# Ranking a mixture-of-experts router with the eight-largest instructions, with one kept copy of the rows and no hardware loop in attention

## The diff under test

Logits of a row are sorted by `v.max`, the experts of the two largest found by `v.max_index`, in place of the comparisons, and the sorted logits are kept for the weights. x is loaded once, into a ring of eight, and read again for the residual. x1 is written once, straight into the kept tile x1_all, whose rows carry a row number and the first expert's number; both scatters read it, and the expert stage works out from these which of two neighbouring rows of y_dram gets the result. The combining stage loads both results of a row with one DMA. The row maxima are transposed as they are, and negated and scaled in the copy that follows. All engines' attention steps are written out instead of looped.

```diff
-        x_in = sb("x_in", [P, RING, RB, C], F32)
-        x_res = sb("x_res", [P, RING, RB, C], F32)
+        x_in = sb("x_in", [P, XIN, RB, C], F32)          # XIN = 8
...
# SyncE, attention
-                        wait(sp, x_lo_made, b.idx - RING + 1)
-                        sp.dma_start(x_in[:, b.slot], rows(b)(x)).then_inc(x_loaded[b.slot], 16)
-                    if b := at(0):
-                        wait(sp, resid_made, b.idx - RING + 1)
-                        sp.dma_start(x_res[:, b.slot], rows(b)(x)).then_inc(res_loaded[b.slot], 16)
+                        wait(sp, resid_made, b.idx - XIN + 1)
+                        sp.dma_start(x_in[:, b.idx % XIN], rows(b)(x)).then_inc(x_loaded[b.idx % XIN], 16)
-                    if b := at(-2):
-                        wait(sp, x1_made, 2 * b.idx + 2)
-                        sp.dma_start(x1_all[...], x1[:, b.slot, 0, :, 0:C]).then_inc(x1_kept[b.slot], 16)
-                run_steps(sp, NB, step, period=2 * RING)
+                run_all(NB, step, -4, 4, RING)            # the same on every engine
...
# GpSimd, scatter
-                            in_=x1[:, b.slot, k, r], in_offset=None).then_inc(scattered[b.slot], 16)
+                            in_=x1_all[:, b.idx * RB + r], in_offset=None).then_inc(scattered[b.slot], 16)
...
# ScalarE
-                    copy(neg_maxT[:, b.slot], f16_proj[0:H, 0:T]).then_inc(neg_maxT_copied, 1)
+                    a.activation(neg_maxT[:, b.slot], ps_proj[0:H, 0:T], ACT.Copy,
+                                 scale=-1.0 / MSCALE).then_inc(neg_maxT_copied, 1)
-                    copy(logits[:, bass.ds(b.idx * RB, RB), :], src).then_inc(logits_copied, 1)
-                    copy(x1[:, b.slot, 1, :, 0:C], x1[:, b.slot, 0, :, 0:C]).then_inc(x1_copied, 1)
...
# VectorE, max_of
                     if u == 0:
-                        wait(dve, neg_max_made, b.idx)
+                        wait(dve, neg_maxT_ready, b.idx)
-                def neg_max_of(b):                        # at s == 11
-                    v.tensor_scalar(neg_max, row_max, -1.0 / MSCALE, None, ALU.mult)
...
# VectorE, ranking
-   above = (f > e); no_less = (f >= e)                   # [P, RB, E, E], s == 8
-   no_less *= earlier                                    # s == 10
-   above = max(above, no_less)                           # s == 11
-   rank = sum(above)                                     # s == 1
-   member = rank < 1.5; pick[k] = rank == k; ranks[...] = rank   # s == 3
+                def top_logits(b):                        # s == 9
+                    dve.wait_ge(logits_copied, b.idx + 1)
+                    for r in range(RB):
+                        v.max(sorted_logits[:, bass.ds(b.idx * RB + r, 1), :]..., score[:, r]).then_inc(ranked, 1)
+                def top_experts(b):                       # s == 10
+                    for r in range(RB):
+                        v.max_index(order[:, r], sorted_logits[...], score[:, r]).then_inc(ranked, 1)
+                def picks(b):                             # s == 1
+                    v.tensor_tensor(pick[:, :, :, :], number..., order[:, :, 0:2]..., ALU.is_equal)
+                def keep_expert(b):                       # s == 1
+                    v.tensor_copy(x1_all[:, b.idx * RB:b.idx * RB + RB, C + 1], order[:, :, 0])
+                def members(b):                           # s == 3
+                    v.tensor_tensor(member[:, :, :], pick[:, 0], pick[:, 1], ALU.add)
...
# TensorE
-                    pe.wait_ge(neg_max_made, b.idx + 1)
+                    pe.wait_ge(max_done, b.idx * UNITS + UNITS)
-                        ins = t.transpose(f16_proj[0:H, r * P:(r + 1) * P], neg_max[:, r], ident16[:, :])
+                        ins = t.transpose(ps_proj[0:H, r * P:(r + 1) * P], row_max[:, r], ident[:, :])
...
# expert stage, VectorE, each tile, ahead of the bias add
+                        v.scalar_tensor_tensor(out=dest[:, b.slot].unsqueeze(2), in0=xs[:, b.slot, :, C + 1:C + 2],
+                                               scalar=expert_no[:, b.idx:b.idx + 1], in1=xs[:, b.slot, :, C:C + 1],
+                                               op0=ALU.not_equal, op1=ALU.add).then_inc(dest_made, 1)
...
# combining stage, SyncE
-                        for dst, first in ((y0, 0), (y1, N)):
-                            sp.dma_start(dst[:, b.slot], tiles_at(y_dram[first:first + N], b.idx * GT, GT)
-                                         ).then_inc(comb_in[b.slot], 16)
+                        sp.dma_start(y01[:, b.slot].rearrange("p n k c -> p n (k c)"),
+                                     y_dram[bass.ds(b.idx * (2 * GT * P), 2 * GT * P)].rearrange(
+                                         "(n p k) c -> p n (k c)", p=P, k=2)).then_inc(comb_in[b.slot], 16)
```

More of the change, by code:

```diff
@@ L31 @@
 NWEIGHTS = 14
-NCONSTS = 22
+NCONSTS = 21
 E = 8
@@ L39 @@
 ROWLEN = C + 4
-RANKING = 9
+XIN = 8
+RANKING = 6
 PLACING = 5
@@ L110, in run_all, with attention @@
         step(lambda d: Batch(t + d, (t + d) // ring, (t + d) % ring, (t + d) % 2) if 0 <= t + d < nb else None)
-def attention(nc, logits, ranks, next_row, x1_all, x, weights, tables, xs_dram, scratch):
+def attention(nc, sorted_logits, next_row, x1_all, x, weights, tables, xs_dram, scratch):
     NB = x.shape[0]
@@ L198, in attention @@
         var_eps = sb("var_eps", [P, RB], F32)
-        x1 = sb("x1", [P, RING, 2, RB, ROWLEN], F32)
         x1T = sb("x1T", [C, T], F32)
         score = sb("score", [P, RB, E], F32)
-        above = sb("above", [P, RB, E, E], F32)
-        no_less = sb("no_less", [P, RB, E, E], F32)
-        rank = sb("rank", [P, RB, E], F32)
+        order = sb("order", [P, RB, E], mybir.dt.uint32)
         pick = sb("pick", [P, 2, RB, E], F32)
@@ L218, in attention @@
         dve_step = sem("dve_step")
-        x_loaded = ring_sems("x_loaded")
-        res_loaded = ring_sems("res_loaded")
+        x_loaded = [sem(f"x_loaded{i}") for i in range(XIN)]
         x_hi_made = sem("x_hi_made")
@@ L249, in attention @@
         max_done = sem("max_done")
-        neg_max_made = sem("neg_max_made")
         neg_maxT_ready = sem("neg_maxT_ready")
@@ L273, in attention @@
         logits_copied = sem("logits_copied")
-        x1_copied = sem("x1_copied")
-        x1_kept = ring_sems("x1_kept")
-        ids_set = sem("ids_set")
+        expert_kept = sem("expert_kept")
         ranked = sem("ranked")
@@ L341, in step @@
                             stack(b, 1, q_stack, at_, part)
-                    if b := at(-2):
-                        wait(sp, x1_made, 2 * b.idx + 2)
-                        sp.dma_start(x1_all[:, bass.ds(b.idx * RB, RB)], x1[:, b.slot, 0, :, 0:C]).then_inc(x1_kept[b.slot], 16)
-                run_steps(sp, NB, step, period=2 * RING)
-                for s in range(RING):
-                    wait(sp, x1_kept[s], 16 * len(range(s, NB, RING)))
+                run_all(NB, step, -4, 4, RING)
             @block.gpsimd
@@ L366, in _ @@
                 made(g.memset(ones[:, :], 1.0))
-                made(g.memset(earlier[:, :, :], 1.0))
-                made(g.memset(x1[:, :, :, :, C:ROWLEN].rearrange("p s k r a -> p (s k r) a"), 0.0))
+                made(g.iota(number[:, :], pattern=[[1, E]], base=0, channel_multiplier=0,
+                            allow_small_or_imprecise_dtypes=True))
                 made(g.iota(next_row[:, :], pattern=[[room(N), E]], base=0, channel_multiplier=0,
                             allow_small_or_imprecise_dtypes=True))
-                made(g.iota(ids[:, :, :], pattern=[[N, 2], [P, RB * NB]], base=0, channel_multiplier=1))
+                made(g.memset(x1_all[:, :, C:ROWLEN], 0.0))
                 pool.wait_ge(consts_made, n[0])
@@ L382, in _ @@
                                      pattern=[[1, P]], channel_multiplier=-1))
-                made(g.affine_select(out=earlier[:, :, :], in_=earlier[:, :, :], compare_op=ALU.is_gt, fill=0.0, base=0,
-                                     pattern=[[1, E], [-1, E]], channel_multiplier=0))
+                g.iota(x1_all[:, :, C:C + 1], pattern=[[2 * P, RB * NB], [0, 1]], base=0, channel_multiplier=2,
+                       allow_small_or_imprecise_dtypes=True).then_inc(consts_made, 1)
+                n[0] += 1
                 made(g.memset(v_aug[:, :, :, :, DC:DC + 1].rearrange("p s r h a -> p (s r h) a"), 1.0))
@@ L439, in scatter @@
                 def scatter(b, k):
[L441 to L444, removed]
+                    wait(pool, x1_made, 2 * b.idx + 2)
+                    wait(pool, expert_kept, b.idx + 1)
+                    wait(pool, placed, PLACING * b.idx + PLACING)
                     for r in range(RB):
@@ L475, in step @@
                         rope_sum_of(b, 3)
-                run_steps(pool, NB, step, period=2 * RING)
+                run_all(NB, step, -4, 4, RING)
                 for s in range(RING):
@@ L487, in x_hi @@
                 def x_hi(b):
-                    act.wait_ge(x_loaded[b.slot], b.turn * 16 + 16)
```

(121 more changed lines are left out.)

19 lines of the change are left out of this document (7 added, 12 removed).

## The computation

```python
# kv_c, q_c: low-rank projections of x [32, 256, 128]; 16 heads of 8 content + 32 rope dims
scores = einsum('bhqd,bhkd->bhqk', q, k) * scale          # causal
x1 = layernorm(x + (softmax(scores) @ v) @ W_o)
logits = x1 @ gate_w.T                                     # 8 experts
top_w, top_i = top_k(softmax(logits), 2)
top_w = top_w / (top_w.sum(-1) + 1e-9)
y = w2[e] . gelu(w1[e] . x1 + b1[e]) + b2[e]               # for the two e of a row
out = layernorm(x1 + sum_k top_w[k] * y[k])
```

## The kernel as it stood

| | |
|---|---|
| median of 3 | 1147.0 us (1146.9 to 1149.13) |
| profiled execution, its own time | 1149.09 us |
| its span in the profile | 1147.1 us, 31807 instructions |
| busy in the span: PE, DVE, ACT, POOL | 943.4, 777.9, 689.5, 756.1 us |
| attention stage | to about 760 us |
| routed tiles on TensorE | about 840 to 1075 us |
| combining stage | about 1080 to 1147 us |

### One profiled run, no edit

One profiled execution on the slowest core, in us unless ns is written; L12 is line 12 of the kernel. 1 busy time (PEld: TensorE's weight loads), 2 busy tenths in 40 slices (PEclk: granted clock), 3 DMA queues, 4 the chain that ended last, 5 costly groups with the idle time before them and its releaser, 6 DMA issues. The chain is left out here.

```text
span 1147.1 us, 31807 instructions
## 1 busy us (share of the span) xinstructions
PE 943.4 (82%) x10021; PEld 781.9 (68%) x10144; DVE 777.9 (68%) x1946; ACT 689.5 (60%) x1683; POOL 756.1 (66%) x839
## 2 busy tenths in 40 slices
PE   3579999999998999989999999893189999999400
PEld 2457777777776777767777777662079999999400
DVE  5587999999997999979999999753431111111285
ACT  1355666666665566646666666561277777777376
POOL 5765566776675767756677677335247877778575
PEclk9799999999998999989999999996599999999755
DMA  1554654564464545634455456411763232321465
GB/s 54 125 106 98 126 116 94 134 133 107 110 136 97 126 94 128 136 96 109 110 135 127 97 125 131 103 35 43 173 165 85 84 83 79 86 79 59 116 185 167
DMA packets 141333, 126.08 MB, mean 110 GB/s; under 512 B 13312, under 2 KB 109840, under 8 KB 141168
## 3 DMA queue, kind: packets, MB, share of 16 engines
q1 hardware_dynamic: 130064, 102.84, 39.0%
q0 software_dynamic: 8640, 17.97, 5.2%
q10 hardware_dynamic: 2464, 3.18, 1.1%
HBM read 32.23 MB, written 24.31 MB: 49 GB/s over the span
## 5 line engine op out<-in xcount | busy, mean ns | idle before, releaser
L542 ACT ACTIVATE p<-ps_exp 128x512 f32<-128x512 f32 x384 | 230.7, 603 | 203.4 <-PE ps_exp L984 130.3
L674 DVE TENSOR_REDUCE row_max<-ps_max 128x2 f32<-128x512 f32 x256 | 174.8, 683 | 41.8 <-PE ps_max L961 38.5
L398 POOL TENSOR_TENSOR rope_sum<-rope_cos,rope_sin 128x512 f32<-128x512 f32 x128 | 164.3, 1283 | 10.4 <-DVE rope_sin L718 10.4
L1289 POOL DMA_INDIRECT y_dram<-ys,xs x142 | 138.7, 977 | 47.7 <-issue 42.6
L1450 DVE TENSOR_TENSOR ys<-ps_y,b_sb 128x256 f32<-128x256 f32 x71 | 30.1, 425 | 196.9 <-PE ps_y L1523 195.8
L446 POOL DMA_INDIRECT xs_dram<-x,row_no x128 | 129.2, 1009 | 32.6 <-issue 30.5
L1523 PE MATMUL ps_y<-w_sb,hid 128*128 x1136 | 139.1, 276 | 4.4 <-DMA w_sb<-w 3.9
L1523 PEld LDWEIGHTS ps_y<-w_sb,hid 128*128 128x128 f32 x1136 | 132.8, 192 | 5.7 <-issue 5.0
L412 POOL TENSOR_TENSOR parts<-rope_sum,parts 128x512 f16<-128x512 f32 x64 | 74.5, 1164 | 71.3 <-ACT parts L485 71.3
L1344 ACT ACTIVATE hid<-ps_h,b_sb 128x256 f32<-128x256 f32 x284 | 111.5, 475 | 13.3 <-PE ps_h L1512 13.2
L959 PE MATMUL ps_max<-k_stack,q_stack 120*128 120x256 f16 x512 | 100.0, 277 | 16.0 <-issue 7.3
(11 more groups left out here) (192 smaller groups left out, 2394.7 us busy)
## 6 DMA issues: line engine op xcount, KB each, us to landing
k_stack<-parts SPq DMA_DIRECT2D x96, 256.0 KB
q_stack<-parts SPq DMA_DIRECT2D x96, 256.0 KB
xs<-xs_dram SPq DMA_DIRECT2D x71, 132.0 KB, 2.3
y<-y_dram SPq DMA_DIRECT2D x32, 256.0 KB, 3.4
k_stack<-parts SPq DMA_DIRECT2D x96, 64.0 KB
q_stack<-parts SPq DMA_DIRECT2D x96, 64.0 KB
x_in<-x SPq DMA_DIRECT2D x32, 128.0 KB, 6.0
x_res<-x SPq DMA_DIRECT2D x32, 128.0 KB, 6.1
```

Of the source, the lines that this page charges most:

```text
L398: g.tensor_tensor(rope_sum[:, s], rope_cos[:, s], rope_sin[:, s], ALU.add).then_inc(sum_done, 1)
L542: a.activation(dst, ps_exp[:, u % 2], ACT.Exp, scale=SCALE).then_inc(exp_done, 1)
L674: v.tensor_reduce(row_max[:, 1, h:h + 2], ps_max[:, u % 2].rearrange("p (h t) -> p h t", h=2), AX.X, ALU.max).then_inc(max_done, 1)
L1289: g.indirect_dma_start(out=y_dram, out_offset=bass.IndirectOffsetOnAxis(ap=xs[:, b.slot, r, C:C + 1].bitcast(I32), axis=0), in_=ys[:, b.sl ...
```

## A guess before measuring

Attention was taken as bound by TensorE and VectorE, both close to full, with TensorE then setting the pace. 25 + 10 + 4 = 39 us, 1147 to 1108; predicted 1110 us, 8 times in 10 between 1090 and 1134.

## Timing with the edit

The changed kernel takes 1159.36 us (median; 1158.16 to 1160.32) against 1147.53 us for the kernel before, measured with it: a ratio of 1.01, 95% interval 1.0083 to 1.0118. It is slower by 12 us, not faster by 37.

What follows compares the result with a forecast made beforehand.

Steps and rivals of the forecast that it cites:

- TensorE then sets the pace: Attention stage: VectorE sheds net 2 to 3 us a batch, TensorE then limits; 0.8 us for about 31 batches, 25 us.
- a way to the other side: Attention stage: next batch's first maximum waits for TensorE's transpose of row maxima; could end at 1158 us; slower 0.11.
- The stand-still itself: Attention stage: VectorE idle about 2.5 us a batch; if over its saving by 0.8, 25 us lost against 14 gained.
- VectorE "loses": Attention stage: VectorE drops negated maximum (1.24 us a batch), membership compare (1.17), first rank compare (1.07), some 1.7 of rank work.
- the 2 to 3 expected: Attention stage: VectorE's net saving in us a batch, after four eight-wide searches and three small operations are added.
- The loop: Attention stage: unrolling the hardware loop removes work lost at its turns, 10 us back.
- Routed tiles: Routed tiles stay bound by TensorE, whose work there doesn't change: 0.
- The combining stage: ScalarE waits 13.2 us for two loads of results; one load with twice the run length gives back about 4 us.

## Afterwards

### Why the prediction was wrong

The forecast was 1110 us (1090 to 1134); the changed kernel takes 1159. **The main cause: a wait that the change moves.** VectorE's first maximum of a batch (one sequence of 256 rows) now waits until TensorE has transposed the maxima of the batch before, since both use the one buffer row_max. Earlier it waited only for an operation of VectorE's own that copied them out, negated. With two buffers for the maxima, and nothing else altered, the changed kernel takes 1118.6 us and 21.65 us a batch instead of 23.07: the wait costs 40.8 us.

Point by point:

- *"TensorE then sets the pace, and I count 0.8 us for about 31 batches", 25 us.* This is where the prediction failed: it took the lighter VectorE's saving into the sum and left the new wait out of it, naming that only as a way to the other side with 0.11 for slower. A batch went from 22.38 us to 23.07, where the sum had it 0.8 us shorter. With the moved wait out of the way a batch takes 21.65 us, 0.73 less than before, so the size for one batch was good. It holds for some 28 batches and not 31: with the negation put back, the expert stage starts 17 us earlier than in the kernel before with its loop written out. The trace before held enough to see the wait coming: twelve rope matmuls (1.48 us), output matmuls and score units stand ahead of the transposes in TensorE's order, and the next maximum stands next in VectorE's.
- *The stand-still itself, "about 2.5 us a batch", and 1158 us if it wins.* It is 2.36 us. What counts is how much of it reaches TensorE. It stands 0.85 us until the first maximum frees a score bank, and 0.58 us at the residual add, which the late VectorE delivers late. Together these are 1.43 us, and the batch is 1.40 us longer than with the negation put back (23.07 against 21.67). The wait for the residual was there before the change too (9.0 us in 17 batches); the lighter ranking removes it, and the stand-still brings it back. The prediction asked whether VectorE's stand-still exceeded its savings. That is the wrong balance: after the change VectorE had fewer busy microseconds and more idle ones, but they lay where TensorE needed its result. That its figure for this case, 1158 us, came near the measured 1159 is in part luck: it set 25 us lost against 14 gained, where 0.69 us over some 28 batches (19 us) and 2.2 us of the combining stage were lost, and 10.6 us gained.
- *VectorE "loses" 1.24 us of negation, 1.17 us of membership and 1.07 us of first compare.* Most of this time was a wait for GpSimd, booked as busy time. With the negation put back into the changed kernel the same operation takes 0.18 us, when it starts 0.04 us ahead of GpSimd's rope sum instead of 0.12 us behind it. In the trace before, a membership compare starts 0.12 us behind such a sum and ends 0.03 us after it, and a first compare starts 0.32 us behind and ends 0.15 us after. The new membership add still takes 1.27 us. VectorE's net relief was 2.3 to 2.8 us a batch all the same (94.9% of 22.38 us in the kernel before with its loop written out; 87.4% of 21.67 with the negation back; 79.7% of 23.07 after), inside the 2 to 3 expected. The Trainium skill, page "SBUF — State Buffer", section "SBUF: two separate sides", calls the SBUF port pair that VectorE and GpSimd share an exclusive lock: a VectorE operation in a two-port mode or with two SBUF inputs (these only against a GpSimd operation that reads SBUF) and one of GpSimd exclude each other, and the first to start keeps the pair for its whole instruction. The rows fit that, 1.24 us against 0.18 us for one operation; in which mode the negation ran, no run here shows.
- *The loop, 10 us.* Right: the kernel before with its steps written out takes 1136.2 us against 1146.8, 10.6 us less, at an unchanged 22.38 us a batch. The two turns cost 5.9 and 5.8 us, each with the shorter batch behind it.
- *Routed tiles, 0.* About right: from the start of the expert stage's setup to the first weighing of results the spans show 274.8 us before and 273.8 after.
- *The combining stage, 4 us back.* Wrong in sign. ScalarE waited for loads of results, and the prediction took the number and length of the loads for the cause. One load of 512 KB lands after 4.1 us, each of two of 256 KB after 3.4, and the stage grew from 63.9 to 66.1 us; with two loads again, from the new layout, it took 64.4 (one execution).

The books by medians: writing the loop out gives 10.6 us (1146.8 to 1136.2), the rest without the moved wait a further 12.7 (to 1123.6), and the direct transposes with the wait take 35.8 (to 1159.4). These are steps from one kernel to the next, so that they add up to the 12.5 us between the first and the last proves nothing by itself; the 11.8 measured side by side differs by the kernel before alone (1147.5 there). The same direct transposes put alone into the old kernel with its loop written out cost 22.0 us, as there TensorE waits for the residual in any case and only the 0.85 us wait for the maximum is new. That the lighter ranking is what shortens the batch is supported by one kernel: with the old comparisons added back as unread extra work a batch takes 22.59 us again, and the kernel 1145.1 us. What the dropped x load and copies of rows are worth alone wasn't tried.

### What to carry to other kernels

When an operation that looks superfluous copies a result into its own buffer, it may be what releases the producer: before folding it into a later engine's work, look up when that engine reads the source, and either count that wait in the sum or give the source two buffers. Judge a lighter engine by whether its results reach the pacing engine earlier, not by its busy time. Where a small operation takes 1.2 us in one place and 0.2 us in another, most of it may be a wait. Look at what another engine runs beside it; the wait can move to the next operation, as it did here when the negation came first and the split behind it took 0.57 us instead of 0.28.

### What the runs showed of the hardware

The two loop turns lengthened their batches by 6.6 and 6.4 us. In the kernel before, TensorE had 3.52 us without work ahead of its first matmuls behind the turn at 352 us, and these then ran slowly: the granted clock was 0.55 over 354 to 358 us and 0.59 over the next four, near the 1.2 GHz level, and twelve rope matmuls took 2.77 us where they take 1.48 otherwise. That batch lost 6.6 us, and the one behind it gave 0.7 back.

```profile
core 0: us, PE busy (x) PEld busy (x) DVE busy (x) ACT busy (x) POOL busy (x), PEclk, DMA share, GB/s
350.00:354.00 4.00, 1.86 (x22) 1.36 (x21) 3.95 (x9) 3.11 (x11) 1.96 (x2) 1.00 0.09 25
354.00:358.00 4.00, 2.56 (x14) 2.17 (x15) 1.38 (x3) 0.85 (x2) 1.36 (x3) 0.55 0.04 10
358.00:362.00 4.00, 4.00 (x25) 2.74 (x24) 0.80 (x2) 0.55 (x2) 0.00 (x0) 0.59 0.00 0
```

Written out, the kernel keeps a granted clock of 1.00 over the same stretches. In the changed kernel the eight-largest instruction takes 154 ns on 8 values a partition, finding the indices 159 ns and its load of the values 76 ns.
